# Second pass of a fused convolution block: chunks in groups of three, two and two, loads one group behind, and the stored chunks' tiles shared among three engines

### What is the reference?

```python
def _gn(v, G=32, eps=1e-5):                      # group norm, 16 channels per group
    g = v.reshape(B_, G, C_ // G, H_, W_)
    m, s = mean(g, (2, 3, 4)), var(g, (2, 3, 4))
    return ((g - m) / sqrt(s + eps)).reshape(v.shape)

def _L0_conv_ref(x, conv, gamma, beta):
    idx = arange(512)[None, :] + arange(512)[:, None]
    kernel = conv[:, 0, 0][idx]                  # 512 x 512 Hankel matrix from 1023 taps
    out = einsum('bchw,oc->bohw', x, kernel)
    mean, var = moments of out over (b, h, w), per channel
    out = (out - mean) * rsqrt(var + 1e-5) * gamma + beta
    return relu(out)

x = x + _L0_conv_ref(_gn(x), conv, gamma, beta)
```

### What was edited?

The groups become (0, 1, 2), (5, 6), (3, 4), (7, 8, 9), (12, 13), (10, 11), six in place of eight, and no chunk travels alone. A load follows the store of the group after its own (`TRIP_LAG` 1), in place of two groups after. Of a stored chunk, tiles 0 and 1 get scale, bias and ReLU on ScalarE (`relu_spilled`) and are added to `x` on GpSimd (`join`); tiles 2 and 3 get scale and bias on VectorE (`scale_spilled`), then ReLU and addition in one VectorE instruction (`finish_spilled`). Before, ScalarE did all four tiles and VectorE all additions. The tables now name the step in which each stored chunk is handled.

```diff
-TRIPS = ((0, 1), (5, 6), (2, 3), (4,), (7,), (8, 9), (12, 13), (10, 11))
-TRIP_LAG = 2
-RELU_AT = (((0, 0), (0, 1)), ((0, 2), (0, 3)), ((1, 0), (1, 1)), ((1, 2), (1, 3)), ((2, 0), (2, 1)), ((2, 2), (2, 3)),
-           ((3, 0),), ((3, 1), (3, 2)), ((3, 3),), ())
-ADD_AT = {2: 0, 4: 1, 6: 2, 9: 3}
+TRIPS = ((0, 1, 2), (5, 6), (3, 4), (7, 8, 9), (12, 13), (10, 11))
+TRIP_LAG = 1
+RELU_AT = (0, 2, 4, 7)
+JOIN_AT = (1, 3, 5, 8)
+SCALE_AT = (0, 2, 5, 7)
+FINISH_AT = (1, 3, 6, 8)
...
+        def spills_at(table, r, start):
+            return [spill for spill, at in enumerate(table) if r == max(at, start)]
... store_out, SyncE
-                        sp.wait_ge(added_spill, 2 * (NSP * j + SPILLED.index(l) + 1))
+                        sp.wait_ge(joined, NSP * j + SPILLED.index(l) + 1)
+                        sp.wait_ge(added_spill, NSP * j + SPILLED.index(l) + 1)
... VectorE
-            def add_spilled(j, spill, half):
+            def scale_spilled(j, spill):
+                dve.wait_ge(bn_ready, 1)
+                dve.wait_ge(y_back[spill], 16 * (j + 1))
+                for ot in range(CH, CT):
+                    yt = y2_slots[spill][:, ot, :]
+                    last = v.tensor_scalar(yt, yt, bn_a[:, ot:ot + 1], bn_b[:, ot:ot + 1], ALU.mult, ALU.add)
+                last.then_inc(spill_scaled, 1)
+
+            def finish_spilled(j, spill):
                 l = SPILLED[spill]
-                tiles = slice(CH * half, CH * half + CH)
-                xk = xbuf[:, l // NCH, tiles, cols(l % NCH)]
-                dve.wait_ge(bn_spill_ready, CT * (NSP * j + spill) + CH * half + CH)
+                xk = xbuf[:, l // NCH, CH:, cols(l % NCH)]
+                dve.wait_ge(spill_scaled, NSP * j + spill + 1)
                 dve.wait_ge(*x_arrival(j, l))
-                v.tensor_tensor(xk, y2_slots[spill][:, tiles], xk, ALU.add).then_inc(added_spill, 1)
+                v.scalar_tensor_tensor(xk, y2_slots[spill][:, CH:], 0.0, xk, ALU.max, ALU.add).then_inc(added_spill, 1)
... pair2, VectorE, after the step's own work
-                    if r + 1 in ADD_AT and not (first and r < 2):
-                        add_spilled(j, ADD_AT[r + 1], 0)
-                    if r in ADD_AT:
-                        if first and r == 2:
-                            add_spilled(j, ADD_AT[r], 0)
-                        add_spilled(j, ADD_AT[r], 1)
+                    for spill in spills_at(SCALE_AT, r, 2 if first else 0):
+                        scale_spilled(j, spill)
+                    for spill in spills_at(FINISH_AT, r, 2 if first else 0):
+                        finish_spilled(j, spill)
... GpSimd
+            def join(j, spill):
+                l = SPILLED[spill]
+                xk = xbuf[:, l // NCH, 0:CH, cols(l % NCH)]
+                pool.wait_ge(bn_spill_ready, NSP * j + spill + 1)
+                pool.wait_ge(*x_arrival(j, l))
+                p.tensor_tensor(xk, y2_slots[spill][:, 0:CH], xk, ALU.add).then_inc(joined, 1)
... pair2, GpSimd, between its two subtractions of a step (sum_lo2_ready, then lo3_ready)
+                    for spill in spills_at(JOIN_AT, r, 3 if first else 0):
+                        join(j, spill)
... ScalarE
-            def relu_spilled(j, r):
-                for spill, ot in RELU_AT[r]:
-                    if ot == 0:
-                        act.wait_ge(y_back[spill], 16 * (j + 1))
+            def relu_spilled(j, spill):
+                act.wait_ge(y_back[spill], 16 * (j + 1))
+                for ot in range(CH):
                     yt = y2_slots[spill][:, ot, :]
-                    a.activation(yt, yt, ACT.Relu, bias=bn_b[:, ot:ot + 1],
-                                 scale=bn_a[:, ot:ot + 1]).then_inc(bn_spill_ready, 1)
+                    last = a.activation(yt, yt, ACT.Relu, bias=bn_b[:, ot:ot + 1], scale=bn_a[:, ot:ot + 1])
+                last.then_inc(bn_spill_ready, 1)
```

More of the change, by code:

```diff
@@ L62, in conv_block_kernel @@
     assert all(sum(a + b for a, b in at) == BLOCKS for at in BLOCKS_AT)
-    assert CT == 4 and FORMED[:2] == [0, 1] and len(RELU_AT) == NF
+    assert CT == 4 and FORMED[:2] == [0, 1] and len(RELU_AT) == NSP
     TRIP_OF = {l: trip for trip, ls in enumerate(TRIPS) for l in ls}
     RESULTS = [(len(TRIPS) - 1, -1)] + [(trip, 0) for trip in range(len(TRIPS) - 1)]
-    assert sorted(TRIP_OF) == list(range(U)) and TRIPS[-1] == tuple(FORMED[-2:])
+    assert sorted(TRIP_OF) == list(range(U)) and set(FORMED[-2:]) <= set(TRIPS[-1])
     assert all(ls[0] // NCH == ls[-1] // NCH for ls in TRIPS)
@@ L235, in conv_block_kernel @@
         bn_spill_ready = sem("bn_spill_ready")
+        spill_scaled = sem("spill_scaled")
+        joined = sem("joined")
         added_spill = sem("added_spill")
@@ L799, in _, with pair2 @@
                 window(j, 1)
-            def pair2(j, first=False, last=False):
+            def join(j, spill):
[4 more added lines that the diff above has]
+                p.tensor_tensor(xk, y2_slots[spill][:, 0:CH], xk, ALU.add).then_inc(joined, 1)
+            def pair2(j, first=False):
                 for r in range(NF):
@@ L813, in _ @@
             for j in range(1, PAIRS):
-                pair2(j, last=j == PAIRS - 1)
+                pair2(j)
         @block.scalar
@@ L971, in pair2 @@
                         relu(before2, r_before2, 1)
[L972 to L976, removed]
+                    for spill in spills_at(RELU_AT, r, 2 if first else 0):
+                        relu_spilled(j, spill)
                     if first and r == 0:
```

### Where does the old version spend its time?

One profiled execution on the slowest core, in us unless ns is written; L12 is line 12 of the kernel. 1 busy time (PEld: TensorE's weight loads), 2 busy tenths in 40 slices (PEclk: granted clock), 3 DMA queues, 4 the chain that ended last, 5 costly groups with the idle time before them and its releaser, 6 DMA issues.

```text
span 2691.1 us, 41044 instructions
## 1 busy us (share of the span) xinstructions
PE 2524.1 (94%) x13892; PEld 1356.4 (50%) x13892; DVE 2411.0 (90%) x3895; ACT 2219.1 (82%) x2722; POOL 1627.5 (60%) x740
## 2 busy tenths in 40 slices
PE   1999999999999999999998999999999999998988
PEld 0555555555555555555554444444444444444444
DVE  7898988989898898989856999999999999999998
ACT  4777777777777777777763999999999999999998
POOL 2666666666666666666661555555555555555554
PEclk9999999999999999999999999999999999999999
DMA  8999999999999999999992899999999999999997
GB/s 283 263 280 279 279 276 282 273 282 278 279 277 285 274 273 282 278 277 281 283 269 104 332 376 391 387 375 380 385 388 387 375 389 387 375 381 380 385 383 297
DMA packets 705696, 853.94 MB, mean 317 GB/s; under 512 B 472753, under 2 KB 560945, under 8 KB 705585
## 3 DMA queue, kind: packets, MB, share of 16 engines
q1 hardware_dynamic: 705584, 852.55, 97.7%
HBM read 470.81 MB, written 264.24 MB: 273 GB/s over the span
## 4 chain that ended last, share of the span: by engine, by line
PE 52%; ACT 22%; DMA 9%; DVE 9%; issue 5%; POOL 2%; SPq 1%; DVEq 0%; ACTq 0%
PE ps_all L1045 25%; PE ps_all L1031 9%; PE ps_all L1033 8%; PE ps_all L1032 8%; DMA xbuf<-x 8%; ACT ps_all L947 7%; ACT arena L921 5%; ACT arena L940 3%; ACT arena L935 2%; DVE arena L681 2%; ACT y_sb L956 2%; DVE arena L665 2%; POOL arena L809 2%; DVE arena L676 2%; ACT arena L956 2%
## 5 line engine op out<-in xcount | busy, mean ns | idle before, releaser
L1031 PE MATMUL ps_all<-arena,d_hi 128*128 128x448 f16 x2048 | 732.2, 358 | 96.6 <-DVE ps_all L689 96.6
L1045 PE MATMUL ps_all<-arena 128*128 128x256 f16 (+2 forms) x4480 | 761.5, 321 | 0.7 <-DMA arena<-arena 0.7
L769 POOL TENSOR_TENSOR arena<-xbuf,arena 128x896 f16<-128x896 f32 x224 | 535.6, 2403 | 338.0 <-ACT arena L848 205.7
L1032 PE MATMUL ps_all<-arena,d_hi 128*128 128x448 f16 x2048 | 731.3, 357 | 0.0
L1033 PE MATMUL ps_all<-arena,d_lo 128*128 128x448 f16 x2048 | 730.9, 357 | 0.0
L809 POOL TENSOR_TENSOR arena<-arena 128x896 f16<-128x896 f32 x160 | 302.4, 1890 | 527.6 <-DVE arena L681 527.6
L1045 PEld LDWEIGHTS ps_all<-arena 128*128 128x128 f16 x4480 | 437.4, 98 | 324.0 <-issue 2.1
L833 ACT ACTIVATE xbuf<-xbuf,coef 128x448 f32<-128x448 f32 (+1 forms) x640 | 529.8, 899 | 0.0
L419 DVE BATCH_NORM_STATS2 x_stats<-xbuf 128x6 f32<-128x448 f32 x896 | 488.2, 608 | 9.0 <-DMA xbuf<-x 9.0
L947 ACT ACTIVATE ps_all<-ps_all,bn_b,bn_a 128x448 f32<-128x448 f32 x640 | 420.6, 697 | 6.0 <-PE ps_all L1033 6.0
L806 POOL TENSOR_TENSOR arena<-arena 128x896 f16<-128x896 f32 x160 | 402.8, 2518 | 37.3 <-ACT arena L935 33.6
(11 more groups left out here) (94 smaller groups left out, 2804.0 us busy)
## 6 DMA issues: line engine op xcount, KB each, us to landing
xbuf<-x SPq DMA_DIRECT2D x154, 1792.0 KB, 12.8
out<-xbuf SPq DMA_DIRECT2D x96, 1792.0 KB, 8.8
xbuf<-x SPq DMA_DIRECT2D x140, 896.0 KB, 6.4
y_scratch<-y_sb SPq DMA_DIRECT2D x64, 896.0 KB, 5.9
y_sb<-y_scratch SPq DMA_DIRECT2D x32, 896.0 KB, 10.5
arena<-y_scratch SPq DMA_DIRECT2D x32, 896.0 KB, 12.1
out<-xbuf SPq DMA_DIRECT2D x32, 896.0 KB, 12.5
arena<-arena SPq DMA_TRANSPOSE x128, 9.8
```

The source lines that it names most:

```text
L769: last = p.tensor_tensor(at[:, 1, ct:ct + step], xbuf[:, h, ct:ct + step, unit_cols(u)], at[:, 0, ct:ct + step], ALU.subtract)
L1031: t.matmul(ps, w[0][:, tile], hi, start=(c == 0 and not add), stop=False, skip_group_check=add)
L1032: t.matmul(ps, w[0][:, tile], lo, start=False, stop=False, skip_group_check=add)
L1045: return t.matmul(out, left, right, start=start, stop=False, skip_group_check=True)
```

### What were the times without the change?

| | before |
|---|---|
| time of the profiled execution | 2692.89 us |
| its span | 2691.1 us |
| second pass, from the first normalised chunk on | about 1461 us to the end |
| one pair: the chain's wait for a load of `x` starts at 1950.89 and again at 2026.97 us | 76.08 us |
| busy in 2000 to 2300 us: PE, DVE, ACT, POOL | 274.99, 281.41, 283.33, 172.06 us |
| DMA share and rate in 2000 to 2300 us | 0.98, 383 GB/s |

### What was expected?

The prediction took second-pass DMA transfers as the bound, with engines able to follow to about 72 us; 1.5 to 2 us less in each of some 15.5 pairs, 23 to 31 us, gave about 2665 us, range 2640 to 2692.

### Faster or slower?

New time over old: 1.0245, so slower.

The kernel after took 2760.0 us (median of 4 runs, 2759.39 to 2760.2) against 2692.28 us before; the ratio is 1.0245, with a 95% interval of 1.0232 to 1.0258. The profiled execution has a span of 2757.5 us against 2691.1.

What follows compares the result with a forecast made beforehand.

Steps and rivals of the forecast that it cites:

- Grouping and loads one group behind: Second-pass transfers, the tightest resource: grouping saves about 1.5 us per pair of images; groups of three may add some tenths.
- single chunks go at a lower rate: Second-pass transfers: 353 GB/s where chunks 4 and 7 travel alone, 412 where pairs of chunks travel.
- The part on the load of chunks 10 and 11: Load now ahead of the store of 5 and 6: three to four us earlier, so ScalarE's wait no longer binds.
- The 76.08 us that I gave a pair: Second pass before the change: time in which a pair of images moves 32 chunks.
- Eight short ones of some 0.54 us: VectorE, per pair: eight 1.47 us additions become four such instructions and eight short ones, about 1.5 us less.
- They fit in the 3.2 us that GpSimd waits in each step: GpSimd, per pair: four new additions of about 2.5 us fit in its waiting time.
- Engines could follow down to about 72 us: Second pass: with the stored chunks' work shared out anew, the engines could follow the transfers down to about 72 us.
- The way to the other side: Slower case: DMA engines run dry while GpSimd's additions delay its second subtraction; one us per pair, 2707 us; chance 0.11.

### Why was the prediction wrong?

I forecast 2665 us, faster; the kernel took 2760.0 us against 2692.28, 2.5% slower.

**Main cause.** The new sharing of the stored chunks makes VectorE and GpSimd keep each other off SBUF. A VectorE instruction with scale and bias from SBUF to SBUF that began while a GpSimd instruction ran was held until that one ended. The new scalings took 1.42 us each, and 0.50 us when they were moved to a place in the step where GpSimd is idle; GpSimd's new additions of 2.2 us held up VectorE's normalising, 0.68 us on average in place of 0.54. VectorE was busy, with the time in which it was held up, for 99.5% of a stretch of 900 us of the second pass, and a pair of images took 80.46 us in place of 76.92. The sharing alone, with the old groups, took 2766.77 us; the groups alone took 2664.03.

**Grouping and loads one group behind: right in size.** I had said that transfers bind and that larger groups save 1.5 us or a little more in each pair. With the new groups alone the kernel took 2664.03 us, and a pair 2.4 us less than before (74.53 against 76.92), at 395 GB/s in place of 383. The forecast had 2665 us by 1.5 to 2 us in each of 15.5 pairs. The saving of 28 us is 1.8 us in each of them; the ten pairs in the middle gained more, and the first pair and the end nothing (83.09 us after 82.84 for the first). That single chunks go at a lower rate, from which I had the 1.5 us, was not tested by itself. The part on the load of chunks 10 and 11, whose wait was not to bind any more, held by half: ScalarE's waits for loads went from 44.8 to 20.1 us in 900. Larger groups and the shorter lag were not told apart. The 76.08 us that I gave a pair was one pair; the mean of ten is 76.92.

**"Eight short ones of some 0.54 us": the step that failed first.** I took the scaling's price from the normalising, which has the same shape. But the normalising came later in the step, when GpSimd was mostly through, and the scaling was put where GpSimd was at work: the first of two began while the second subtraction was ending, the other after GpSimd had begun its next one. The operation's price was right (0.50 us in the moved place), and what happens to it next to GpSimd was not in the sum. It made VectorE's share for the stored chunks 17.2 us in a pair, where I had 10.2 (4 x 1.47 + 8 x 0.54), and it had been 11.8.

**"They fit in the 3.2 us that GpSimd waits in each step": the second.** The time was there, but it wasn't free. It is just the time in which VectorE normalises, sums and subtracts, and GpSimd then waits for that subtraction. With all scaling back on ScalarE and only the additions on GpSimd, a step that held one took 9.07 us, about 1.6 more than the like step without it, and the kernel 2755.5 us. With these additions on VectorE as well it took 2687.07 us: four more instructions of 1.47 us in a pair and yet 4.5 us less in each. An addition on VectorE cost it 1.47 us, and made GpSimd's first subtraction 0.85 us longer, which fell into GpSimd's idle time.

**"Engines could follow down to about 72 us": fell with these two.** It was nearly true of the kernel before, whose ten steps add up to 73.0 us where no load is late. After the change a pair takes 80.46 us with hardly any wait for a load. Of the 7.5 us between, the scalings make 5.0 (a step with two of them 8.72 us, in place of 7.47 with an addition) and the additions on GpSimd 2.5. Without GpSimd's additions the kernel took 2718.48 us and a pair 77.98, still with the scalings at 1.42 us. So neither the scaling nor the addition alone is the whole cause; each costs by itself, and they share the loss.

**The way to the other side.** I had named GpSimd's additions delaying its second subtraction, at one us in a pair, together with loads that come late. The second subtraction did come later, and by more, with a chance of 0.11 given to all of this, but by another way: the addition was over (at 1979.60 us in one step), and GpSimd then waited 2.46 us for VectorE, whose normalising it had held up. Late loads had no part: ScalarE waited for loads 2.0 us in 900. The DMA engines ran at 94%, and the sequencer waited 584.4 us in 900 for VectorE's results and 117.9 for stores to land, less than the 162.8 with the new groups alone, where the engines stayed full.

**What the rows before had shown.** GpSimd's first subtraction took 2.54 us on average and its second, of the same shape, 1.89. In the kernel before, the group of the second subtraction and two first ones:

```profile
L809 POOL TENSOR_TENSOR arena<-arena 128x896 f16<-128x896 f32 x104 | 196.6, 1890 | 337.7 <-DVE arena L681 337.7
...
1972.99 1.88 POOL L806 TENSOR_TENSOR arena<-arena 128x896 f16<-128x896 f32 x1 [0.35 <-ACT arena L935]
...
1980.14 2.74 POOL L806 TENSOR_TENSOR arena<-arena 128x896 f16<-128x896 f32 x1
```

Only the one at 1980.14 stood beside an addition of VectorE, begun at 1979.66, and there are eight such steps in ten. That difference was this collision already, seen from the side that had time to spare. I took it for the price of an operation. VectorE's 1.47 us for an addition was no bare price either: one that began when GpSimd had 0.18 us left took 1.13 us.

The Trainium skill (page SBUF — State Buffer, section Who interferes with whom) has the rule that VectorE and GpSimd hold their common ports for a whole instruction, and that ScalarE waits for neither; by that rule the scaling belongs on ScalarE, and the additions in VectorE instructions that begin before GpSimd's first subtraction. The times agree: the kernel with that arrangement and the new groups, 2664.03 us, was the fastest of all measured. Whether ScalarE ever waits for the two was not tried.

### What carries over to other kernels?

Before work goes to an engine with idle time, see what the other engines do in that idle time: GpSimd's 3.2 us of waiting in each step were the time of VectorE's SBUF work, and here an addition put there held that work up. Price an instruction that VectorE is to run beside GpSimd from instances that stand beside GpSimd, and take two averages for the same operation and shape as a sign that something holds one of them up. Where a change has two parts, sum each by itself: here the groups alone gave 1.1%, and the sharing on top of them took 3.6% (2664.03 to 2760.0 us).

### What I had not expected of the hardware

Who pays depends on who begins. A VectorE addition with both inputs in SBUF, begun at 1992.14, cost GpSimd 0.85 us; two VectorE scalings that began at 1983.42 lost the place between them to GpSimd at 1983.90 and cost VectorE about 1.8 us (2.77 us for two, 0.50 each alone). Moving the scaling away didn't end the wait but handed it on: normalising went from 0.68 to 1.02 us. And with the new groups alone SyncE waited 162.8 us in 900 for stores to land, with the loads one group behind, while the DMA engines stayed full (share 1.01).
